# Moving the tail of a selective scan's sum, and one weight split, to TensorE in a Mamba block followed by eight dense experts

## The edit

- The sum of chunk 1: GpSimd's chain adds states 1 to 11 into state 0. TensorE adds D times xc (two diagonal matmuls), the chain's sum and states 12 to 15 in `ps_y`, and VectorE's gate reads that bank. VectorE's `dx`, `add_late` and the add in `gate1` go.
- The fourth expert's low half is made on TensorE (identity times weight, minus identity times high half, into `ps_m`), ScalarE copies it out. GpSimd's `split_lo 3` goes. Matmuls on zeros beside it: 20 in place of 38.
- The first expert's high half is cast by ScalarE during chunk 0's decays, not by VectorE before the first scan; `silu_z(1)` moves behind the second pair.
- All four tables are laid out anew.

```diff
-         ... "out_proj": 11.25, "turn_h": 12.75, "ffn1 0": 13.1667, ... "turn_x": 15.75, "turn_y": 25.75}
+PE_AT = {"spread_c 2": -3.5, ... "spread_c 6": 7.25,
+         "sum_dx": 9.5625, "spread_c 7": 9.625, "sum 0": 9.6875, "sum 12": 9.75, "sum 13": 9.8125,
+         "sum 14": 9.875, "sum 15": 9.9375, "out_proj": 10.25, "turn_h": 11.75, "ffn1 0": 12.1667,
+         ... "turn_x": 14.75, "turn_y": 22.75}
-         "scan 6": -1.6667, "read 5": -1.3333, "scan 7": -0.75, "read 6": -0.5, "scan 8": -0.25, "scan 9": 0.5,
-         ... "dx": 7.5, "add_late": 9.3333, "gate": 9.6667, "norm2": 10.5, ...
+         ... "scan 6": -3.6667, "read 6": -3.3333, "scan 7": -1.5, "read 7": -0.6667,
+         "scan 8": -0.3333, "scan 9": 0.5, ... "scan 13": 6.5, "scan 14": 7.2, "scan 15": 7.4,
+         "read 12": 7.6, "read 13": 7.8, "read 14": 9.2, "read 15": 9.4, "gate": 9.6, "norm2": 9.8, ...
...
+CHAIN = 11
+BY_TENSOR = (3,)
...
+            def sum_dx():
+                pe.wait_ge(scanned, NS + BANKED[-1] + 1)
+                for t in range(NT):
+                    mm(ps_y[:, tile(t)], diag_d[:, t, :], xc[:, 1, tile(t)], start=(t == 0), stop=False)
+
+            def sum_slot(n):
+                if n == 0:
+                    pe.wait_ge(acc_made, CHAIN)
+                else:
+                    pe.wait_ge(read_out, NS + n + 1)
+                mm(ps_y[:, :], ident[:, :], state[:, n, :], start=False, stop=(n == NS - 1)).then_inc(y_summed, 1)
...
+            def low_half(k):
+                e, part = BY_TENSOR[k // 2], k % 2
...
+                mm(ps_m[:, :], ident[:, :], w_stage[:, e % STAGE_RING, part, :], start=True, stop=False)
+                mm(ps_m[:, :], minus_r[:, :], w_hi[:, e, part, :], start=False, stop=True).then_inc(low_summed, 1)
...
-            wake(38, ps_m)
+            low_half(0)
+            wake(10, ps_u[0])
+            low_half(1)
+            wake(10, ps_u[0])
...
+            def copy_low(k):
+                act.wait_ge(low_summed, k + 1)
+                fn(w_lo[:, BY_TENSOR[k // 2], k % 2, :], ps_m[:, :], ACT.Copy).then_inc(low_copied, 1)
...
-                if n == 2:
-                    split_hi(1)
+                if n in (2, 5):
+                    split_hi(n // 3)
...
+            def gate(c):
+                dve.wait_ge(y_summed, NS + SUMS * c)
+                dve.wait_ge(sz_ready, c + 1)
+                since(dve, out_done, c)
+                tt(y2[:, :], ps_y[:, :], sz[:, c, :], ALU.mult).then_inc(y2_ready, 1)
-            def dx():
-                dve.wait_ge(acc_made, NS - 5)
-                dve.wait_ge(out_done, 1)
-                for t in range(NT):
-                    stt(y2[:, tile(t)], xc[:, 1, tile(t)], col("D", t), state[:, 0, tile(t)], ALU.mult, ALU.add).then_inc(dx_added, 1)
...
-            split_hi(0)
             for i in range(DA0_RING - 1):
                 zero_ps(i)
```

More of the change, by code:

```diff
@@ L31 @@
 PACKED = _at
[L37 to L41, removed]
[7 rows of a table removed]
@@ L49 @@
[L49 to L57, removed]
@@ L59 @@
-POOL_AT = {"split_lo 2": 0.5, "rsqrt 1 0": 6.5, "split_lo 3": 7.3333, "split_lo 4": 7.6667, "acc 1": 8.25,
[6 rows of a table removed]
+PE_AT = {"spread_c 2": -3.5, "spread_c 3": -2.5, "spread_c 4": 0.25, "spread_c 5": 1.25, "spread_c 6": 7.25,
+         "sum_dx": 9.5625, "spread_c 7": 9.625, "sum 0": 9.6875, "sum 12": 9.75, "sum 13": 9.8125,
[3 rows of a table added]
+DVE_AT = {"scan 0": -10.5, "scan 1": -9.6667, "scan 2": -9.3333, "scan 3": -8.6667, "read 0": -8.3333,
[7 rows of a table added]
+ACT_AT = {"decay 0": -8.7308, "split_hi 3": -8.4615, "split_hi 4": -8.1923, "decay 1": -7.9231,
+          "decay 7": -7.6538, "decay 2": -7.3846, "decay 8": -7.1154, "decay 3": -6.8462, "copy_low 0": -6.5769,
+          "decay 9": -6.3077, "decay 4": -6.0385, "copy_low 1": -5.7692, "decay 10": -5.5, "head_h": -5.2308,
+          "decay 11": -4.9615, "decay 5": -4.6923, "head_relu 0": -4.4231, "head_relu 1": -4.1538,
+          "head_relu 2": -3.8846, "decay 12": -3.6154, "head_relu 3": -3.3462, "decay 13": -3.0769,
+          "decay 6": -2.8077, "decay 14": -2.5385, "decay 15": -2.2692, "head_x": -1, "split_hi 5": 0.5,
+          "split_hi 6": 2.3333, "silu_z": 2.6667, "split_hi 7": 5.5, "split_down 0": 8.5, "turned_h": 10.1667,
+          "split_down 1": 10.3333, "relu 0": 10.5, "split_down 2": 10.6667, "relu 1": 10.8333, "relu 2": 11.3333,
+          "relu 3": 11.6667, "split_down 3": 13.5, "split_down 4": 14.3333, "high_x": 14.6667, "take_sum": 17.5,
+          "split_down 5": 18.5, "split_down 6": 20.5, "split_down 7": 22.5}
@@ L67 @@
+POOL_AT = {"split_lo 2": 0.5, "split_lo 4": 3.5, "rsqrt 1 0": 6.5, "acc 1": 7.5, "acc 2": 8.5, "acc 3": 9.5,
[6 rows of a table added]
 DECAYS = [list(range(16)), sorted(range(16), key=lambda n: ACT_AT[f"decay {n}"])]
 BANKED = [2, 3, 4, 5, 6, 15]
+CHAIN = 11
+BY_TENSOR = (3,)
 def placed(table, start, end):
@@ L96, in build @@
     TOTAL = NCH * NS
+    SUMS = NS - CHAIN
     SPLITS = range(PAIRS - 2, NCH * PAIRS - 2)
@@ L127, in build @@
         ident_r = sb("ident_r", [P, P], F32R)
+        minus_r = sb("minus_r", [P, P], F32R)
         diag_d = sb("diag_d", [P, NT, P])
@@ L211, in build @@
         w_hi_made, w_lo_made = [sem(f"w_hi_made{e}") for e in range(NE)], sem("w_lo_made")
+        minus_made, low_summed, low_copied = sem("minus_made"), sem("low_summed"), sem("low_copied")
         wd_hi_made, wd_lo_made = sem("wd_hi_made"), sem("wd_lo_made")
@@ L228, in build @@
         bc_rows = [sem(f"bc_rows{c}") for c in range(NCH)]
-        w_first, dA_ready, w_ready, scanned, read_out, y_summed, dx_added, acc_made, late_added = (
-            sem("w_first"), sem("dA_ready"), sem("w_ready"), sem("scanned"), sem("read_out"), sem("y_summed"), sem("dx_added"),
-            sem("acc_made"), sem("late_added"))
+        w_first, dA_ready, w_ready, scanned, read_out, y_summed, acc_made = (
+            sem("w_first"), sem("dA_ready"), sem("w_ready"), sem("scanned"), sem("read_out"), sem("y_summed"), sem("acc_made"))
         y2_ready, out_done, x1_ready, xs_ready, hT_ready, xs1_ready = (
@@ L254, in split_turn, with lo_turn @@
             return (e - SPLITS.start // 2) % NE
+        def lo_turn(e):
+            return len([k for k in range(e + 1) if k not in BY_TENSOR])
         def loads_of(q):
@@ L279, in load_expert @@
                     sp.wait_ge(w_hi_made[e - STAGE_RING], 1)
-                since(sp, w_lo_made, e - STAGE_RING + 1)
+                    if e - STAGE_RING in BY_TENSOR:
+                        sp.wait_ge(low_summed, 2 * BY_TENSOR.index(e - STAGE_RING) + 2)
+                    else:
+                        sp.wait_ge(w_lo_made, lo_turn(e - STAGE_RING))
                 slot = w_stage[:, e % STAGE_RING, :, :]
@@ L506, in ffn2 @@
                     last.then_inc(ffn2_done, 1)
+            def low_half(k):
+                e, part = BY_TENSOR[k // 2], k % 2
+                pe.wait_ge(stage_loaded[e % STAGE_RING], 2 * DMA * (e // STAGE_RING + 1))
+                pe.wait_ge(w_hi_made[e], 1)
+                pe.wait_ge(minus_made, 1)
+                since(pe, low_copied, k)
+                mm(ps_m[:, :], ident[:, :], w_stage[:, e % STAGE_RING, part, :], start=True, stop=False)
+                mm(ps_m[:, :], minus_r[:, :], w_hi[:, e, part, :], start=False, stop=True).then_inc(low_summed, 1)
             def up(c, p):
                 g, (e, half) = c * PAIRS + p, divmod(p, 2)
-                pe.wait_ge(w_lo_made, e + 1)
+                if e in BY_TENSOR:
+                    pe.wait_ge(low_copied, 2 * BY_TENSOR.index(e) + 2)
+                else:
+                    pe.wait_ge(w_lo_made, lo_turn(e))
                 pe.wait_ge(w_hi_made[e], 1)
@@ L531, in down @@
                         pe.wait_ge(bc_ready, NCH)
+                        pe.wait_ge(low_copied, 2 * len(BY_TENSOR))
                     since(pe, yT_ready, c)
@@ L580, in beside @@
                         spread_c(1, i)
+                    if name == "sum_dx":
+                        sum_dx()
+                    if name == "sum":
+                        sum_slot(i)
                     if name == "out_proj":
@@ L637, in _ @@
             beside(-4, -3)
-            wake(6, ps_m)
+            pe.wait_ge(scanned, NS + 2)
+            wake(6, ps_g[1])
+            pe.wait_ge(low_copied, 2)
             for f, dst in enumerate((ps_g[1], ps_u[1], ps_m)):
@@ L645, in _ @@
             beside(-3, -2)
-            wake(34, ps_m)
+            wake(34, ps_u[1])
             turn23(2, 0, ps_g[1])
             beside(-2, -1)
-            wake(10, ps_m)
+            wake(10, ps_u[1])
             for g in range(NCH * PAIRS):
@@ L779, in split_down, with minus_ident @@
                 fn(wd_hi[:, e, :], w_down[:, e, :], ACT.Copy).then_inc(wd_hi_made, 1)
+            def minus_ident():
+                act.wait_ge(ident_made, 1)
+                fn(minus_r[:, :], ident[:, :], ACT.Copy, scale=-1.0).then_inc(minus_made, 1)
+            def copy_low(k):
```

(26 more changed lines are left out.)

## What the kernel has to compute

```python
def mamba(x):                                   # d_inner 256, 16 states
    xi, z = split(x @ in_proj_w.T)
    xc = silu(causal_conv(xi, 4 taps) + conv_b)
    dt, B, C = split(xc @ x_proj_w.T);  dt = softplus(dt @ dt_proj_w.T + b)
    h_n[t] = exp(dt[t] * A_n) * h_n[t-1] + dt[t] * B_n[t] * xc[t]    # n = 0..15
    y = sum_n h_n * C_n + D * xc
    return (y * silu(z)) @ out_proj_w.T
x = x + mamba(layernorm(x))
x = x + relu(layernorm(x) @ ffn_w1.T + b1) @ ffn_w2.T + b2
x = layernorm(x_in + x)
out = layernorm(x + sum over 8 experts of (silu(x @ Wg) * (x @ Wu)) @ Wd)
```

## Baseline

| what | value |
|---|---|
| median of 3 runs | 161.93 us (161.02 to 171.7) |
| profiled execution | 161.07 us, slowest core's span 159.3 us |
| PE / DVE / ACT / POOL busy | 138.0 / 120.3 / 91.6 / 106.5 us |
| TensorE busy, from 66 to 98 us of the span | 26.0 of 32 us |
| TensorE busy, from 98 to 114 us, and from 118 to 142 us | 16.0 of 16 us, 23.9 of 24 us |
| granted clock, 70 to 74 us and 74 to 78 us (1.00 in nearly all others) | 0.85, 0.73 |
| POOL busy, from 38 to 98 us | 58.6 of 60 us |

### Its profile

The page is one execution under the profiler, slowest core; times in us unless marked ns, Lnnn a source line. Parts: engine busy times, 40 slices in busy tenths (PEclk is TensorE's granted clock), DMA queues, the critical chain, the costliest instruction groups (busy, mean ns, idle before and its releaser), DMA issues.

```text
span 159.3 us, 2711 instructions; the slowest of 8 cores (156.5 to 159.3 us)
## 1 busy us (share of the span) xinstructions
PE 138.0 (87%) x895; PEld 116.3 (73%) x895; DVE 120.3 (76%) x202; ACT 91.6 (58%) x173; POOL 106.5 (67%) x89
## 2 busy tenths in 40 slices
PE   7993489999869999778989768999979999999970
PEld 5662368565427889568978757998959999999970
DVE  2596799999899889999599999642566566676742
ACT  4479599887959399761312115338337665556510
POOL 1559499999999999999979996629903330005001
PEclk9999758999999999996999999999999999999998
DMA  3997296796389896000000000000000000000011
GB/s 91 160 209 258 39 253 139 94 269 171 114 167 292 132 242 233 19 0 0 4 0 2 0 0 4 0 0 0 6 0 0 0 4 0 0 0 4 2 33 33
DMA packets 11405, 11.84 MB, mean 74 GB/s; under 512 B 1208, under 2 KB 7544, under 8 KB 11392
## 3 DMA queue, kind: packets, MB, share of 16 engines
q1 hardware_dynamic: 11088, 11.57, 29.9%
q10 hardware_dynamic: 304, 0.11, 0.4%
HBM read 11.35 MB, written 0.33 MB: 73 GB/s over the span
## 4 chain that ended last, share of the span: by engine, by line
POOL 25%; PE 25%; issue 19%; DMA 14%; DVE 11%; SPq 3%; ACT 1%; POOLq 1%; DVEq 0%; ACTq 0%
POOL state L1189 11%; DMA b_rep<-bc_dram 6%; DMA w_stage<-wu 6%; POOL w_lo L1215 5%; POOL wd_lo L1222 4%; POOL state L1197 3%; PE ps_g L522 3%; PE ps_g L518 3%; PE ps_g L519 2%; PE ps_u L522 2%; PE ps_u L518 2%; PE ps_m L550 2%; PE ps_u L519 2%; DVE state L974 2%; DVE state L966 2%
## 5 line engine op out<-in xcount | busy, mean ns | idle before, releaser
L1189 POOL TENSOR_TENSOR state<-u,b_rep 128x512 f32<-128x512 f32 x31 | 41.5, 1364 | 2.6 <-ACT b_rep L732 2.5
L785 ACT ACTIVATE sg<-ps_g 128x512 f32<-128x512 f32 x32 | 19.1, 597 | 38.5 <-PE ps_g L522 38.5
L1054 DVE TENSOR_TENSOR hm<-sg,ps_u 128x512 f32<-128x512 f32 x32 | 21.8, 683 | 19.7 <-PE ps_u L522 12.7
L1222 POOL TENSOR_TENSOR wd_lo<-w_down,wd_hi 128x512 fp32r<-128x512 f32 x8 | 10.9, 1382 | 23.9 <-ACT wd_hi L779 23.9
L518 PE MATMUL ps_g<-x_hi,w_lo 128*128 128x256 f32 x64 | 19.8, 309 | 4.4 <-DVE hm L1054 3.8
L1215 POOL TENSOR_TENSOR w_lo<-w_stage,w_hi 128x1024 fp32r<-128x1024 f32 x8 | 18.9, 2368 | 5.0 <-ACT w_hi L773 5.0
L1197 POOL TENSOR_TENSOR state<-state 128x512 f32<-128x512 f32 x13 | 21.2, 1629 | 1.5 <-DVE state L974 0.9
L522 PE MATMUL ps_g<-x_lo,w_hi 128*128 128x256 f32 x64 | 18.2, 285 | 0.6 <-DVE x_lo L1043 0.5
L522 PE MATMUL ps_u<-x_lo,w_hi 128*128 128x256 f32 x64 | 18.0, 282 | 0.0
L519 PE MATMUL ps_u<-x_hi,w_hi 128*128 128x256 f32 x64 | 18.0, 282 | 0.0
L518 PE MATMUL ps_u<-x_hi,w_lo 128*128 128x256 f32 x64 | 18.0, 282 | 0.0
(11 more groups left out here) (179 smaller groups left out, 350.9 us busy)
## 6 DMA issues: line engine op xcount, KB each, us to landing
b_rep<-bc_dram SPq DMA_DIRECT2D x12, 256.0 KB, 5.4
w_stage<-wg SPq DMA_DIRECT2D x8, 256.0 KB, 4.0
w_stage<-wu SPq DMA_DIRECT2D x8, 256.0 KB, 4.6
w_down<-wd SPq DMA_DIRECT2D x8, 256.0 KB, 5.7
state<-conv_rows SPq DMA_DIRECT2D x1, 512.0 KB, 7.6
w_sb<-w SPq DMA_DIRECT2D x2, 256.0 KB, 6.6
xf<-x SPq DMA_DIRECT2D x2, 128.0 KB, 3.4
win_sb<-win SPq DMA_DIRECT2D x2, 128.0 KB, 3.4
```

Of the source, the lines that this page charges most:

```text
L785: fn(sg[:, p % 2, :], ps_g[p % 2][:, :], ACT.Silu).then_inc(silu_ready, 1)
L1054: tt(hm[:, p % 2, :], sg[:, p % 2, :], ps_u[p % 2][:, :], ALU.mult).then_inc(hm_ready, 1)
L1189: tt(both(state[:, n, :]), both(u[:, c, :]), twice(b_rep[:, q % B_RING, tile(n % 2)]), ALU.mult).then_inc(w_ready, 1)
L1222: tt(wd_lo[:, e, :], w_down[:, e, :], wd_hi[:, e, :].bitcast(F32), ALU.subtract).then_inc(wd_lo_made, 1)
```

## On the chip

The kernel now needs 2.5% less time.

| | before | changed |
|---|---|---|
| median | 161.13 us | 156.94 us |
| ratio | | 0.975, 95% interval 0.971 to 0.979 |
| profiled execution, slowest core's span | 161.07 us, 159.3 us | 157.82 us, 156.0 us |
| PE / DVE / ACT / POOL busy | 138.0 / 120.3 / 91.6 / 106.5 us | 141.4 / 112.2 / 94.1 / 99.9 us |

The change takes 4.2 us off; the forecast was 159.0 us (156.8 to 161.4).

A forecast was written before the change was run, and what follows sets the result against it. VectorE sets the pace until chunk 0's last scan, TensorE idles 6 of 32 us from 66.5 to 98 us, then is full. Front 1.2, middle 1 and end 0.8, about 3 us off 161.9: 159.0 us, range 156.8 to 161.4.

The forecast's parts named there:

- Front: Before the first state: VectorE gives up the cast (1.19 us, after 1.32 us of weight wait); 1.2 us off everything behind.
- The head: Chunk 0 before the first pair: a scan and a read (2.3 us) moved ahead lengthen it by up to 1.9 us.
- The middle: Expert pairs, 66.5 to 98 us: VectorE sheds 3.9 us, TensorE gets 5.6 us where idle 6 us; net 1 us.
- "and its like": Middle stretch: the 1.26 us stall and similar ones were said to shrink too, with no size given.
- The end: Chunk 1's first pair: output projection three microseconds earlier, so TensorE's 0.8 us wait there goes.
- The clock: Behind the 1.92 us stall before the third pair: perhaps a microsecond of the lowered clock goes with that stall.
- The other side: At the sums TensorE is already the pace: 5.6 us come on top, longer head eats front's gain; 163 us.

## Review

### Why the prediction was right, and where it was off

**The outcome.** The changed kernel takes 156.94 us for 161.13, at the very edge of the range (156.8 to 161.4), and the gain of 4.2 us is larger than the 3 us forecast. A gain of over 2% had the smaller chance, 0.37 against 0.55 for within 2%, and the forecast started from 161.9 us, where more executions gave 161.1. The main cause is that TensorE no longer waits for VectorE between the first and the tenth expert pair: on a core that kept full clock, this stage took 27.4 us before, with TensorE busy 21.4, and takes 19.6 us now, with TensorE busy all of it. By windows on core 1, the kernel with only the cast moved, then the changed one (start and end, length, then busy us of PE, PEld, DVE, ACT and POOL, the granted clock and the DMA share):

```profile
65.45:92.85 27.40, 21.36 (x149) 19.28 (x149) 26.83 (x31) 9.01 (x14) 26.97 (x16) 1.00 0.00 1
```
```profile
67.36:86.97 19.61, 19.58 (x148) 18.67 (x145) 18.72 (x22) 8.74 (x13) 19.18 (x12) 1.00 0.00 1
86.97:113.28 26.31, 26.31 (x167) 22.35 (x165) 13.60 (x31) 9.71 (x19) 17.32 (x12) 1.00 0.00 1
```

This is what TensorE waited for in that stage before, on core 1 (us in total, times, longest); 1.3 us more stood right before the tenth pair, for VectorE's product too. In the changed kernel no core waits more than 0.2 us from 69 to 120 us.

```profile
PE ps_g L518 <- DVE hm L1054: 1.9, 1, 1.9
PE ps_c L433 <- DVE state L974: 1.2, 1, 1.2
PE ps_b L433 <- DVE state L974: 1.1, 1, 1.1
PE ps_g L522 <- DVE x_lo L1043: 0.5, 1, 0.5
```

VectorE has 18.7 us of work there and not 26.8. What left the stage left it by order alone: a scan and a read (2.9 us) now come ahead of the first pair, and the last two scans and four reads, some 5 us, which stood ahead of the product that the tenth pair waits for, now come behind it, the last two reads even behind the tenth pair's own product. The D product wasn't in this stage before either, and with the sum put back on VectorE and GpSimd the stage still took 19.6 us.

**Order and work needed each other.** Neither half of the change gains alone. The new work in the old order took 163.4 us: the stage stayed at 27.1 us, because the products of the pairs and the spreads of C still waited for the same scans and bunched reads. (A spread of C multiplies the rows of C out over the partitions for a read, into a bank that an earlier read has to leave first.) The new order with the sum on VectorE and GpSimd took 164.2 us: the stage shrank to 19.6 us, but the postponed scans and reads, the D product and the adds then stood ahead of the gate, the two adds stretched from 0.69 to 2.67 and 1.56 us beside GpSimd, TensorE waited 4.3 us for the gate, and its clock fell to 0.54. On the profiled core of the changed kernel TensorE works at the sums from 90.6 us on while VectorE makes up postponed reads until 93.3 us, and the D product and the adds, 3.9 us, no longer stand between those reads and the gate. That the four engines' orders had to change together is not shown; they were only changed together.

**Front: right in size, through the slowest cores.** The forecast took 1.2 us for the first cast, now on ScalarE. That part alone gave 160.1 for 161.07 us, ratio 0.992. It works on the slowest cores: on four of eight the cast waited 0.9 to 1.5 us for a weight's DMA, so the first state started anywhere from 15.2 to 17.4 us, and now within 15.1 to 16.0. The cast's own 1.19 us, which the forecast named as the saving, brought the four cores without that wait nothing.

**The head: right in kind, GpSimd's part missed.** The forecast said the scan and the read moved ahead lengthen chunk 0's way to the first pair by up to 1.9 us. The first pair starts 1.9 us later than with the cast alone (67.3 against 65.4 us), though not only by VectorE's order. On core 1 the norm ahead of the first root comes 1.4 us later, behind one more scan, but the root itself 2.4 us later (54.88 for 52.44 us), behind a low half on GpSimd, and VectorE stands idle for it, 1.2 us on seven cores and 2.4 us on one. GpSimd was full there (58.3 us busy from 38 to 98 us before; the 58.6 in the table above is wrong). With that low half moved behind the first root, the second came 1.3 us late and the first pair 0.6 to 1.5 us later. When the low half that TensorE now makes was given back to GpSimd in that kernel, the head took 1.3 us more. That the whole delay came out at 1.9 us, the bound forecast from VectorE's order alone, is luck.

**The middle: the step that was mis-sized.** The forecast set single stalls (1.92 us before the third pair, given back by the longer head, 1.26 us "and its like", perhaps a microsecond of clock) against 5.6 us of sums and expected 1 us net. From the first pair on, by the starts of the pairs, it was: first to tenth pair 7.8 us less, tenth to seventeenth 3.4 us more (26.3 for 22.9 us), longer head 1.9 us: 2.4 us net, for 1.8 forecast with the end. Two terms were off. It named 3.2 us of stalls, where all 6.0 us of TensorE's idle time went; what it didn't name are two spreads of C that waited 2.3 us for a read of VectorE, and 0.5 us for the low half of x. Two spreads of C also left the stage, 1.0 of the 1.8 us by which TensorE is busy less. And it charged the sums 5.6 us, by the length of isolated rows, 0.94 us a state; back to back they take 0.78 us, and all 4.6 us. The 1 us isn't added up from the terms beside it, so that it came this near is in part luck.

**The end: right.** The forecast took 0.8 us for the wait at chunk 1's first pair. It was 0.7 us on core 1 before, and the changed kernel has no such wait; it is part of the 2.4 us.

**The clock: right.** The forecast allowed "perhaps a microsecond". With the cast alone, three of eight cores fell towards 1.2 GHz behind the idle 1.9 us ahead of the third pair and came 0.9 us later to the tenth; the changed kernel has no such idle time, and all its cores keep full clock beside the pairs. The slowest core's span fell by 3.3 us from the kernel with the cast alone (158.4 to 155.1 in an execution of 156.9), where the median core's pair 31 came 2.4 us earlier. So the 4.2 us are about 1 for the cast, 2.4 for the middle and the end, and 0.9 for the clock. The Trainium skill, "TensorE: Matmul & The Clock Gate", What's actually happening, says that the engine's default is the throttled state and that activity releases it; the rows agree, 0.58 granted from 72.4 to 76.5 us behind an idle 1.92 us on the profiled core of before, and 0.55 behind an idle 2.13 us in the head of the changed kernel's slowest core. But the length of the idle time doesn't settle it: five cores kept 1.00 behind the same 1.9 us.

**The other side**, the way in which the forecast said it could fail, was that the sums come on top of a TensorE that is already the pace, 163 us. It is what the kernel does in the old order (163.4 us); the new one first makes the room.

### What to carry to other kernels

When a queue of one engine holds up another, look at what stands ahead of each product in that queue, not at the sum of its work: taking 3.9 us of work from VectorE gained nothing until the order was changed too. Look also at small matmuls that wait for a bank to be read: here they were over a third of TensorE's idle time. Work that is moved to the engine at the end of the chain pays only where that engine would wait anyway; place it over the stretch in which the other one makes up postponed work. And judge by all cores: a wait for a DMA or a clock that falls on some of the cores counts in full when the metric is the slowest.

### What the runs showed of the hardware

- The granted clock after equal idle times differed between cores of one execution: with only the cast moved, 1.9 us of idle TensorE were followed by 0.57 to 0.64 from 72 to 76 us on three cores and by 1.00 on five; in the kernel before it was two and six. A stall of that size is a gamble that eight cores take together.
- GpSimd's add of a 128x512 tile takes 1.26 us alone, 1.25 us beside VectorE's scan with decays in PSUM, and 2.0 to 2.2 us beside scans with decays in SBUF. Those scans take 1.33 to 2.14 us on this core, against 1.2 us with decays in PSUM. The Trainium skill, "GPSIMD Engine Reference", Specifications, says that GpSimd's SBUF interfaces are shared with VectorE and contended by instructions with two SBUF inputs; the trace agrees, on the changed kernel's core 5:

```profile
59.12 1.25 POOL L1231 TENSOR_TENSOR state<-state 128x512 f32<-128x512 f32 x1
...
61.58 1.26 POOL L1231 TENSOR_TENSOR state<-state 128x512 f32<-128x512 f32 x1
...
71.84 4.39 POOL L1231 TENSOR_TENSOR state<-state 128x512 f32<-128x512 f32 x2
```
```profile
58.80 1.22 DVE L1030 TENSOR_TENSOR_SCAN state<-ps_y,state 128x512 f32<-128x512 f32 x1
...
71.28 1.68 DVE L1030 TENSOR_TENSOR_SCAN state<-dA,state 128x512 f32<-128x512 f32 x1
```
